# Weight quantisation in the opening: one pass on each of three engines

## The chip, the cores and the metric

The kernel runs on one core of a Trainium2 chip. The metric is the device time of one execution in microseconds (us), taken as the median of several runs. A separate profiled execution gives the rows shown below. The engines are TensorE (PE; its weight loads are PEld), VectorE (DVE), ScalarE (ACT), GpSimd (POOL) and the queues that issue DMAs (SP for most of them).

## The reference, cut to what matters

```python
def reference(x, adj, sf, weight, wgt_alpha, act_alpha, act_alpha2):
    # x (2048, 512), adj (2048, 2048), weight (512, 512), all float32
    w = (weight - mean(weight)) / std(weight, ddof=1)
    wq = round(abs(clip(w / wgt_alpha, -1, 1)) * 7) * sign(w)          # levels -7 .. 7
    xq = round(minimum(x / act_alpha, 1) * 15)
    support = relu(xq @ wq * act_delta * wgt_delta)
    sq = round(minimum(support / act_alpha2, 1) * 15)
    x1 = layernorm(x + (adj @ sq) * act_delta2)
    S = (adj + adj.T) * 0.5 + I;  d = rowsum(S) ** -0.5
    y = (adj @ (d[:, None] * S * d[None, :])) @ x1
    return layernorm(x1 + y)
```

The change touches only the first lines of the body: how the 512x512 weight becomes integers from -7 to 7, and when the x levels are made beside it.

## The kernel before, in words

Rows are cut in blocks of 128 partitions: x has NB = 16 blocks of 512 columns, the weight has FC = 4 chunks of 128 rows by 512 columns. All engines run their own hand-written program; the order inside an engine is fixed, and engines are tied by counting semaphores.

The opening, up to about 20 us:

- SyncE loads the four weight chunks into `wr`, then blocks of x into `xr`, then the adjacency into `nat`. (`wr`, `t1`, `ones`, `spike` are views of `at_lo`, `xr` is a view of `at_hi`, so these names stand in the profile. The sums of squares `wbn` are a view of `dump`.)
- TensorE keeps itself busy with transposes of the identity that nobody reads, `keep_warm(n)` (L901): 22 at first, then 9, 4, 12, 5 and 8 between the pieces of real work.
- VectorE takes `bn_stats` of each chunk (L580) and `bn_aggr` (L582, semaphore `w_mom`). TensorE sums over partitions with a matmul by ones (L910), VectorE makes minus the mean (L599, `w_step` 1) and the rest of the variance (L600, L601); a second matmul (L913) and L607 give the variance (`w_step` 4); GpSimd raises it to the power -0.5 (L333); VectorE makes the factor `wst[:, 7]` = 7 / (std * wgt_alpha) (L630, `w_step` 5).
- The weight: ScalarE adds minus the mean to each chunk (L488, `w_mean`); VectorE multiplies by the factor and takes the minimum with 7 (`scale_w`, L635, `w_top`), then the maximum with -7 and adds MAGIC = 1.5 * 2^23, which rounds to an integer (`level_w`, L640, `w_level`); ScalarE subtracts MAGIC and writes `wi` in the matmul's fp32r type (`weight_int`, L412, `wi_done`).
- The x: VectorE divides by the scale and bounds (`clip_x`, L595, `x_clip`); GpSimd multiplies by 15 and adds MAGIC (`levels`, L338, `x_int`), all blocks 0 to 5 in a row; TensorE transposes (`turn_x`, L930, four 128x128); ScalarE subtracts MAGIC (`x_hi`, L398); VectorE writes the remainder (`x_lo`, L624, `xl_done`).
- `times_w(b)` (L947) multiplies block b by the weight in eight matmuls, two for each chunk; for b = 0 each pair waits for its chunk of `wi`. Behind `times_w(0)` TensorE goes on with `turn_x(2)`. Then follow, for each block, `relu` on ScalarE (L407), `clip` on VectorE (L672) and the write of `q_u` on GpSimd (L344).

After the opening TensorE multiplies by the transposed adjacency (L991), by the normalised one (L1061) and a last time (L1084), to the end at 528 us. The adjacency's transposes (L964) lie between, with `at_high` on ScalarE (L428) and `at_low` on VectorE (L677) behind them.

VectorE's order in the opening, written out by hand:

```python
scale_w(0)
level_w(0)
scale_w(1)
level_w(1)
scale_w(2)
x_lo(0)
level_w(2)
clip_x(2, 1)
scale_w(3)
level_w(3)
x_lo(1)
clip_x(3, 1)
```

Of the kernel before, what the change touches and what calls it, by code (L numbers as in the profile page):

```python
# [10 lines left out]
ALU = mybir.AluOpType  # L11
ACT = mybir.ActivationFunctionType
# [3 lines left out]
MAGIC = 1.5 * 2.0 ** 23  # L16
# [6 lines left out]
BITS_W = 7.0  # L23
SF, ALPHA_W, ALPHA_A, ALPHA_A2 = range(4)


def build(nc, x, adj, sf, weight, wgt_alpha, act_alpha, act_alpha2, out):
    N, F = x.shape
    NB = N // P
    FC = F // P  # L30
# [18 lines left out]
    with ExitStack() as ctx:  # L49
        def sb(name, shape, dt):  # L50
            return ctx.enter_context(nc.sbuf_tensor(name, shape, dt))

        def sem(name):
            return ctx.enter_context(nc.semaphore(name))
# [14 lines left out]
        pinv = sb("pinv", [P, 4], F32)  # L69
        c1 = sb("c1", [P, 1], F32)  # L70
        k2 = sb("k2", [P, 1], F32)
        wst = sb("wst", [P, 8], F32)
# [35 lines left out]
        wr = at_lo[:, 6:6 + FC, N // 2:N].bitcast(F32)  # L108
# [24 lines left out]
        w_step = sem("w_step")  # L133
        w_stat = sem("w_stat")
        w_mom = sem("w_mom")
        w_tot = sem("w_tot")
        w_mean = sem("w_mean")
        w_top = sem("w_top")
        w_level = sem("w_level")
        wi_done = sem("wi_done")  # L140
# [178 lines left out]
        def _(pool):  # L319
# [8 lines left out]
            nc.gpsimd.affine_select(out=ident[:, :], in_=ident[:, :], compare_op=ALU.not_equal, fill=1.0,  # L328
                                    base=0, pattern=[[-1, P]], channel_multiplier=1).then_inc(ident_done, 1)

            pool.wait_ge(w_step, 4)
            pool.wait_ge(consts, 4)
            nc.gpsimd.tensor_tensor(wst[:, 6:7], wst[:, 5:6], nhalf[:, 0:1], ALU.pow).then_inc(w_tot, 1)  # L333

            def levels(b):

                pool.wait_ge(x_clip, b + 1)
                nc.gpsimd.tensor_scalar(xr[:, b, :], xr[:, b, :], BITS_A, MAGIC, ALU.mult, ALU.add).then_inc(x_int, 1)  # L338

            for b in range(6):  # L340
                levels(b)
            for b in range(NB):
                pool.wait_ge(clip_done, b + 1)
# [48 lines left out]
        def _(act):  # L392
            def x_hi(b):

                act.wait_ge(xt_done, b + 1)
                if b >= 4:
                    act.wait_ge(s1_ready, b - 3)
                nc.scalar.activation(xit[:, b % 4, 0, :], ps[:, XT[b % 3], :], ACT.Copy, bias=-MAGIC).then_inc(xh_done, 1)  # L398
# [7 lines left out]
                    act.wait_ge(par_step, 6)  # L406
                nc.scalar.activation(t1[:, b % 2, :], ps[:, b % 2, :], ACT.Relu, scale=c1[:, 0:1]).then_inc(s1_free, 1)  # L407

            def weight_int(c):

                act.wait_ge(w_level, c + 1)
                nc.scalar.activation(wi[:, c, :], wr[:, c, :], ACT.Copy, bias=-MAGIC).then_inc(wi_done, 1)  # L412

            def sum_rows(S, j, h):

# [68 lines left out]
            act.wait_ge(consts, 4)  # L484
            nc.scalar.activation(wst[:, 4:5], nhalf[:, 0:1], ACT.Copy)
            act.wait_ge(w_step, 1)
            for c in range(FC):
                nc.scalar.activation(wr[:, c, :], wr[:, c, :], ACT.Identity, bias=wst[:, 3:4]).then_inc(w_mean, 1)  # L488
            weight_int(0)
            x_hi(0)  # L490
            weight_int(1)
            x_hi(1)
            weight_int(2)
            weight_int(3)
            x_hi(2)
            sums = [3, 4, 6, 7, 9, 10, 11, 12]
            for b in range(NB):
# [73 lines left out]
        def _(dve):  # L571
            def step(s, n, ins):

                ins.then_inc(s, 1)
                dve.wait_ge(s, n)
# [13 lines left out]
            def clip_x(b, blocks):  # L589

                for g, (first, _) in enumerate(LOADS):
                    if first == b:
                        dve.wait_ge(ld_x[g], 16)
                v = xr[:, b:b + blocks, :]
                nc.vector.tensor_scalar(v, v, pinv[:, ALPHA_A:ALPHA_A + 1], 1.0, ALU.mult,  # L595
                                        ALU.min).then_inc(x_clip, blocks)
# [24 lines left out]
            def x_lo(b):  # L621

                dve.wait_ge(xh_done, b + 1)
                nc.vector.scalar_tensor_tensor(out=xit[:, b % 4, 1, :], in0=ps[:, XT[b % 3], :], scalar=-MAGIC,  # L624
                                               in1=xit[:, b % 4, 0, :].bitcast(F32), op0=ALU.add,
                                               op1=ALU.subtract).then_inc(xl_done, 1)


            dve.wait_ge(w_tot, 3)
            step(w_step, 5, nc.vector.tensor_scalar(wst[:, 7:8], wst[:, 6:7], pinv[:, ALPHA_W:ALPHA_W + 1], BITS_W,  # L630
                                                    ALU.mult, ALU.mult))

            def scale_w(c):
                dve.wait_ge(w_mean, c + 1)
                nc.vector.tensor_scalar(wr[:, c, :], wr[:, c, :], wst[:, 7:8], BITS_W, ALU.mult,  # L635
                                        ALU.min).then_inc(w_top, 1)

            def level_w(c):
                dve.wait_ge(w_top, c + 1)
                nc.vector.tensor_scalar(wr[:, c, :], wr[:, c, :], -BITS_W, MAGIC, ALU.max, ALU.add).then_inc(w_level, 1)  # L640

            def row_max(S, j, h):

# [96 lines left out]
            def degree_term(S):  # L740
# [2 lines left out]
                nc.vector.scalar_tensor_tensor(out=deg[:, :], in0=colsum[:, :, S], scalar=inv_a[:, S:S + 1],  # L743
                                               in1=deg[:, :], op0=ALU.mult, op1=ALU.add).then_inc(dg_step, 1)

            scale_w(0)
            level_w(0)
            scale_w(1)
            level_w(1)
            scale_w(2)  # L750
            x_lo(0)
            level_w(2)
            clip_x(2, 1)
            scale_w(3)
            level_w(3)
            x_lo(1)
            clip_x(3, 1)
            factors()
# [119 lines left out]
            for h in range(2):  # L878
                c = LAST[h]
# [9 lines left out]
            for h in range(2):  # L889
                c = slice(h * F // 2, (h + 1) * F // 2)  # L890
# [4 lines left out]
        def _(pe):  # L895
            pe.wait_ge(ident_done, 1)

            def keep_warm(n):

                for _ in range(n):  # L900
                    nc.tensor.transpose(ps[:, TB, 0:P], ident[:, :], ident[:, :])  # L901
# [3 lines left out]
            pe.wait_ge(ones_done, 1)  # L905
            pe.wait_ge(ld_par, 64)
            nc.tensor.matmul(ps[:, TB + 1, 0:4], ones, par[:, :], start=True, stop=True).then_inc(par_all, 1)
            keep_warm(9)
            pe.wait_ge(w_mom, 1)
            nc.tensor.matmul(ps[:, TB + 3, 0:1], ones, wst[:, 0:1], start=True, stop=True).then_inc(w_tot, 1)  # L910
            keep_warm(4)
# [216 lines left out]
```

## Time and profile before

| what | us |
|---|---|
| median of 3 runs | 529.79 |
| lowest and highest | 529.7, 530.15 |
| the profiled execution: its own time | 530.59 |
| the profiled execution: span from first to last instruction | 528.5 |
| TensorE busy in the span | 519.6 (98%) |
| VectorE, ScalarE, GpSimd busy | 313.5, 195.1, 96.9 |

The span is counted from the first to the last instruction of the profile; every time of a row is counted from the span's start. The page has the whole, the timeline lists instructions in order of time with the idle time before them and who ended it, and the list of waits sums such idle times.

### The profile page before, as it was taken

The numbers are of one execution on the slowest core, as the hardware profiler recorded it, in microseconds if no ns is written. First come the engines' busy times: TensorE is split into PE (matmuls) and PEld (weight loads), VectorE is DVE, ScalarE is ACT, GpSimd is POOL, SyncE is SP. The second block draws the span as 40 slices with busy tenths as digits, with TensorE's granted clock in tenths as the row PEclk, the third lists the DMA queues.
The fourth block names the chain that finished last, engine by engine and source line by source line (L and its number), as shares of the span: only waits on it lengthen the run. The fifth ranks groups of instructions, "written<-read, shape, count | busy, mean of one in ns | idle before, by whom it ended". The sixth has DMA issues, their size and how long they took to land.

```text
span 528.5 us, 6722 instructions
## 1 busy us (share of the span) xinstructions
PE 519.6 (98%) x2618; PEld 273.0 (52%) x2618; DVE 313.5 (59%) x469; ACT 195.1 (37%) x361; POOL 96.9 (18%) x185
## 2 busy tenths in 40 slices
PE   8999999999999999999999999999999999999996
PEld 7688656455564444444444444444444444444444
DVE  5897788987798555889879979831031211111122
ACT  3688767888773233233233233311011010010000
POOL 2554000544256463000000000000011100010001
PEclk9999999999999999999999999999999999999999
DMA  8900545958436633323323233303022111112111
GB/s 291 404 22 1 182 176 164 307 189 292 184 120 232 211 134 120 103 100 117 116 84 120 87 113 98 102 0 120 0 81 79 41 64 57 40 41 79 41 40 40
DMA packets 27240, 63.34 MB, mean 120 GB/s; under 512 B 2633, under 2 KB 2889, under 8 KB 27081
## 3 DMA queue, kind: packets, MB, share of 16 engines
q1 hardware_dynamic: 24816, 55.45, 30.9%
q0 software_dynamic: 2240, 7.34, 3.6%
q8 instruction: 20, 0.33, 0.2%
q10 hardware_dynamic: 152, 0.13, 0.1%
q14 instruction: 12, 0.09, 0.0%
HBM read 50.33 MB, written 11.53 MB: 117 GB/s over the span
## 4 chain that ended last, share of the span: by engine, by line
PE 60%; DVE 0%; POOLq 0%; DVEq 0%; issue 0%; POOL 0%
PE ps L1084 31%; PE ps L1061 28%; DVE bb L729 0%; POOLq L49 0%; DVE x1t L891 0%; DVE lnb L881 0%; DVEq L49 0%; DVE bst L884 0%; DVE mv L886 0%; POOL rv L387 0%
## 5 line engine op out<-in xcount | busy, mean ns | idle before, releaser
L1061 PE MATMUL ps<-nat,bb 128*128 128x512 f16 x768 | 166.1, 379 | 0.1
L1061 PEld LDWEIGHTS ps<-nat,bb 128*128 128x128 f16 x768 | 75.0, 98 | 91.0 <-DVE bb L729 0.6
L697 DVE SCALAR_TENSOR_TENSOR lnb<-ps,c,lnb 128x512 f32<-128x512 f32 x31 | 23.2, 747 | 130.5 <-PE ps L1084 130.3
L991 PE MATMUL ps<-q_u,at_hi 128*128 128x512 f16 x256 | 97.0, 379 | 0.0
L991 PE MATMUL ps<-q_u,at_lo 128*128 128x512 f16 x256 | 97.0, 379 | 0.0
L440 ACT ACTIVATE x1t<-lnb,rv 128x512 f32<-128x512 f32 x31 | 25.2, 811 | 173.3 <-POOL rv L360 173.3
L472 ACT ACTIVATE bb<-sa,dk 128x512 f16<-128x512 f32 x64 | 43.9, 716 | 101.9 <-DVE sa L713 57.0
L1084 PE MATMUL ps<-nat,at_hi 128*128 128x512 f16 (+2 forms) x272 | 76.7, 366 | 0.0
L1084 PE MATMUL ps<-q_u,at_hi 128*128 128x512 f16 (+2 forms) x272 | 76.7, 366 | 0.0
L729 DVE SCALAR_TENSOR_TENSOR bb<-sa,dk,bb 128x512 f16<-128x512 f32 x64 | 47.1, 763 | 31.5 <-ACT bb L472 31.2
L353 POOL TENSOR_TENSOR rv<-mv,cst 128x1 f32<-128x1 f32 x15 | 2.9, 190 | 291.1 <-DVE mv L702 291.1
L677 DVE SCALAR_TENSOR_TENSOR at_lo<-ps,s_a,at_hi 128x512 f16<-128x512 f32 x64 | 45.0, 745 | 12.9 <-ACT at_hi L428 12.9
L428 ACT ACTIVATE at_hi<-ps,s_a 128x512 f16<-128x512 f32 x64 | 43.4, 685 | 19.1 <-PE ps L964 13.7
L1084 PE MATMUL ps<-q_u,at_lo 128*128 128x512 f16 (+2 forms) x136 | 49.5, 366 | 0.0
L1084 PE MATMUL ps<-nat,at_lo 128*128 128x512 f16 (+2 forms) x136 | 49.5, 366 | 0.0
L713 DVE SCALAR_TENSOR_TENSOR sa<-at_lo,inv_a,sa 128x1024 f32<-128x1024 f16 x32 | 42.0, 1312 | 1.1
L709 DVE SCALAR_TENSOR_TENSOR sa<-at_hi,inv_a,sa 128x1024 f32<-128x1024 f16 x32 | 40.9, 1278 | 1.7 <-DMA sa<-in_adj_dram 1.7
L1084 PEld LDWEIGHTS ps<-q_u,at_hi 128*128 128x128 f16 x272 | 26.3, 98 | 29.6
L1084 PEld LDWEIGHTS ps<-nat,at_hi 128*128 128x128 f16 x272 | 26.3, 98 | 29.4
L991 PEld LDWEIGHTS ps<-q_u,at_lo 128*128 128x128 f16 x256 | 25.1, 98 | 25.5
L991 PEld LDWEIGHTS ps<-q_u,at_hi 128*128 128x128 f16 x256 | 25.1, 98 | 25.0
L645 DVE TENSOR_REDUCE rmax<-nat 128x1 f32<-128x1024 f32 x32 | 37.3, 1208 | 0.4 <-DMA nat<-in_adj_dram 0.4
(105 smaller groups left out, 480.7 us busy)
## 6 DMA issues: line engine op xcount, KB each, us to landing
nat<-in_adj_dram SPq DMA_DIRECT2D x32, 512.0 KB, 7.6
sa<-in_adj_dram SPq DMA_DIRECT2D x32, 512.0 KB, 3.6
lnb<-in_x_dram SPq DMA_DIRECT2D x16, 256.0 KB, 3.2
x_scratch<-x1t POOLq DMA_DIRECT2D x16, 256.0 KB, 2.8
lnb<-x_scratch SPq DMA_DIRECT2D x16, 256.0 KB, 2.7
out_dram<-x1t SPq DMA_DIRECT2D x15, 256.0 KB, 2.0
at_hi<-in_x_dram SPq DMA_DIRECT2D x3, 1024.0 KB, 12.8
z_scratch<-bb POOLq DMA_DIRECT2D x12, 256.0 KB, 3.7
```

The costliest lines, as they stand in the source:

```text
L428: nc.scalar.activation(at_hi[:, k, S * F:(S + 1) * F], ps[:, TB + k % 4, :], ACT.Copy, scale=s_a[:, S:S + 1], accum_out=colsum[:, k, S:S + ...
L440: nc.scalar.activation(x1t[:, i, :], ts[:, i, :], ACT.Identity, scale=rv[:, i, 1:2], bias=rv[:, i, 2:3]).then_inc(ln_out, 1)
L472: nc.scalar.activation(bb[:, n % 2, 0, kk, :], sa[:, n % 2, kk, :], ACT.Copy, scale=dk[:, k:k + 1]).then_inc(bh_done, 1)
L645: nc.vector.tensor_reduce(rmax[:, h * J + j:h * J + j + 1], nat[:, j, h * (N // 2):(h + 1) * (N // 2)], AX.X, ALU.max, apply_absolute_valu ...
L677: nc.vector.scalar_tensor_tensor(out=at_lo[:, k, S * F:(S + 1) * F], in0=ps[:, TB + k % 4, :], scalar=s_a[:, S:S + 1], in1=at_hi[:, k, S * ...
L697: nc.vector.scalar_tensor_tensor(out=ts[:, i, :], in0=src, scalar=scale, in1=xe[:, i, :], op0=ALU.mult, op1=ALU.add).then_inc(freed, 1)
L709: nc.vector.scalar_tensor_tensor(out=v, in0=at_hi[:, 2 * p:2 * p + 2, G * F:(G + 1) * F], scalar=inv_a[:, G:G + 1], in1=v, op0=ALU.mult, o ...
L713: nc.vector.scalar_tensor_tensor(out=v, in0=at_lo[:, 2 * p:2 * p + 2, G * F:(G + 1) * F], scalar=inv_a[:, G:G + 1], in1=v, op0=ALU.mult, o ...
L729: nc.vector.scalar_tensor_tensor(out=bb[:, n % 2, 1, kk, :], in0=sa[:, n % 2, kk, :], scalar=dk[:, k:k + 1], in1=bb[:, n % 2, 0, kk, :], o ...
L991: mm = nc.tensor.matmul(ps[:, m % J, :], a[:, k, m * P:(m + 1) * P], q_sb[:, k, :], start=(k == 0 and a is at_hi), stop=(k == NB - 1 and a ...
L1061: mm = nc.tensor.matmul(ps[:, u_bank(i), :], bb[:, n % 2, a, kk, j * P:(j + 1) * P], z[:, k, t, :], start=(k == 0 and a + t == 0), stop=(k ...
L1084: mm = nc.tensor.matmul(out, a[:, k, b * P:(b + 1) * P], u[:, t, c], start=(k == order[0] and a is at_hi and t == 0), stop=(k == order[-1] ...
```

## The change

The weight's two VectorE passes and its ScalarE pass are cut anew. ScalarE multiplies by the factor (`weight_scale`, semaphore `w_top`), VectorE bounds to -7 .. 7 in one pass (`bound_w`, `w_level`), and GpSimd adds and takes away MAGIC in one pass and writes `wi` (`weight_int`). The mean of chunk 3 is added on GpSimd instead of ScalarE (`w_mean_pool`). GpSimd does the four `weight_int` behind `levels(0)` and `levels(1)` and ahead of `levels(2)`. ScalarE's order becomes scale 0, scale 1, `x_hi(0)`, scale 2, scale 3, `x_hi(1)`, `x_hi(2)`. The second group of warming transposes has six instead of nine.

```diff
@@ gpsimd
+            pool.wait_ge(w_step, 1)
+            nc.gpsimd.tensor_scalar(wr[:, FC - 1, :], wr[:, FC - 1, :], wst[:, 3:4], None, ALU.add).then_inc(w_mean_pool, 1)
             pool.wait_ge(w_step, 4)
             pool.wait_ge(consts, 4)
             nc.gpsimd.tensor_tensor(wst[:, 6:7], wst[:, 5:6], nhalf[:, 0:1], ALU.pow).then_inc(w_tot, 1)
...
-            for b in range(6):
+            def weight_int(c):
+
+                pool.wait_ge(w_level, c + 1)
+                nc.gpsimd.tensor_scalar(wi[:, c, :], wr[:, c, :], MAGIC, -MAGIC, ALU.add, ALU.add).then_inc(wi_done, 1)
+
+            levels(0)
+            levels(1)
+            for c in range(FC):
+                weight_int(c)
+            for b in range(2, 6):
                 levels(b)
@@ scalar
-            def weight_int(c):
-
-                act.wait_ge(w_level, c + 1)
-                nc.scalar.activation(wi[:, c, :], wr[:, c, :], ACT.Copy, bias=-MAGIC).then_inc(wi_done, 1)
+            def weight_scale(c):
+
+                if c == FC - 1:
+                    act.wait_ge(w_mean_pool, 1)
+                else:
+                    act.wait_ge(w_mean, c + 1)
+                act.wait_ge(w_step, 5)
+                nc.scalar.activation(wr[:, c, :], wr[:, c, :], ACT.Copy, scale=wst[:, 7:8]).then_inc(w_top, 1)
...
-            for c in range(FC):
+            for c in range(FC - 1):
                 nc.scalar.activation(wr[:, c, :], wr[:, c, :], ACT.Identity, bias=wst[:, 3:4]).then_inc(w_mean, 1)
-            weight_int(0)
+            weight_scale(0)
+            weight_scale(1)
             x_hi(0)
-            weight_int(1)
+            weight_scale(2)
+            weight_scale(3)
             x_hi(1)
-            weight_int(2)
-            weight_int(3)
             x_hi(2)
@@ vector
-            def scale_w(c):
-                dve.wait_ge(w_mean, c + 1)
-                nc.vector.tensor_scalar(wr[:, c, :], wr[:, c, :], wst[:, 7:8], BITS_W, ALU.mult,
-                                        ALU.min).then_inc(w_top, 1)
-
-            def level_w(c):
+            def bound_w(c):
                 dve.wait_ge(w_top, c + 1)
-                nc.vector.tensor_scalar(wr[:, c, :], wr[:, c, :], -BITS_W, MAGIC, ALU.max, ALU.add).then_inc(w_level, 1)
+                nc.vector.tensor_scalar(wr[:, c, :], wr[:, c, :], BITS_W, -BITS_W, ALU.min, ALU.max).then_inc(w_level, 1)
...
-            scale_w(0)
-            level_w(0)
-            scale_w(1)
-            level_w(1)
-            scale_w(2)
+            bound_w(0)
+            bound_w(1)
             x_lo(0)
-            level_w(2)
+            bound_w(2)
             clip_x(2, 1)
-            scale_w(3)
-            level_w(3)
+            bound_w(3)
             x_lo(1)
             clip_x(3, 1)
@@ tensor
-            keep_warm(9)
+            keep_warm(6)
```

VectorE also no longer waits for its own factor (L630); it only counts `w_step` up to 5, which ScalarE now waits for.

## Rows read from the trace of the kernel before

**Rows 1.** The page: TensorE's busy time, granted clock by slice, the chain.
```profile
PE 519.6 (98%) x2618; PEld 273.0 (52%) x2618; DVE 313.5 (59%) x469; ACT 195.1 (37%) x361; POOL 96.9 (18%) x185
...
PEclk9999999999999999999999999999999999999999
...
PE ps L1084 31%; PE ps L1061 28%; DVE bb L729 0%; POOLq L49 0%; DVE x1t L891 0%; DVE lnb L881 0%; DVEq L49 0%; DVE bst L884 0%; DVE mv L886 0%; POOL rv L387 0%
```

**Rows 2.** TensorE's waits, whole span: us in total, times, longest us.
```profile
PE ps L947 <- ACT wi L412: 0.8, 1, 0.8
PE ps L930 <- POOL at_hi L338: 0.4, 1, 0.4
...
PE ps L964 <- DVE at_lo L677: 0.3, 1, 0.3
```

**Rows 3.** Timeline of TensorE: start us, us, engine, line, operation, count, idle before.
```profile
1.72 4.96 PE L901 MATMUL ps<-ident 128*128 128x128 f32 x22 [1.72 <-POOL ident L328]
...
6.75 1.49 PE L901 MATMUL ps<-ident 128*128 128x128 f32 x9
8.08 0.28 PE L910 MATMUL ps<-wst,at_lo 128*128 128x1 f32 x2
...
11.27 0.66 PE L930 MATMUL ps<-ident,at_hi 128*128 128x128 f32 x4 [0.40 <-POOL at_hi L338]
...
12.74 1.04 PE L901 MATMUL ps<-ident 128*128 128x128 f32 x8
14.18 1.73 PE L947 MATMUL ps<-wi,xit 128*128 128x512 f32 x6 [0.40 <-DVE xit L624]
16.72 0.73 PE L947 MATMUL ps<-wi,xit 128*128 128x512 f32 x2 [0.81 <-ACT wi L412]
17.29 0.60 PE L930 MATMUL ps<-ident,at_hi 128*128 128x128 f32 x4
```

**Rows 4.** Timeline of VectorE in the opening.
```profile
7.21 0.26 DVE L582 BATCH_NORM_AGGREGATE wst<-dump 128x2 f32<-128x24 f32 x1
...
8.40 0.16 DVE L599 TENSOR_SCALAR wst<-ps 128x1 f32<-128x1 f32 x1 [0.69 <-PE ps L910]
...
10.54 0.22 DVE L630 TENSOR_SCALAR wst<-wst,pinv 128x1 f32<-128x1 f32 x1 [0.45 <-POOL wst L333]
10.79 0.70 DVE L635 TENSOR_SCALAR at_lo<-at_lo,wst 128x512 f32<-128x512 f32 x1
11.53 0.72 DVE L640 TENSOR_SCALAR at_lo<-at_lo 128x512 f32<-128x512 f32 x1
...
14.77 0.48 DVE L635 TENSOR_SCALAR at_lo<-at_lo,wst 128x512 f32<-128x512 f32 x1
15.28 0.72 DVE L640 TENSOR_SCALAR at_lo<-at_lo 128x512 f32<-128x512 f32 x1
```

**Rows 5.** Timeline of GpSimd in the opening.
```profile
9.78 0.72 POOL L333 TENSOR_TENSOR wst<-wst,nhalf 128x1 f32<-128x1 f32 x1 [8.11 <-DVE wst L607]
10.59 0.62 POOL L338 TENSOR_SCALAR at_hi<-at_hi 128x512 f32<-128x512 f32 x1
...
11.30 0.67 POOL L338 TENSOR_SCALAR at_hi<-at_hi 128x512 f32<-128x512 f32 x1
...
14.94 0.79 POOL L338 TENSOR_SCALAR at_hi<-at_hi 128x512 f32<-128x512 f32 x1 [2.97 <-DVE at_hi L595]
```

**Rows 6.** VectorE's groups by form, 0 to 60 us: busy us, mean ns.
```profile
L624 DVE SCALAR_TENSOR_TENSOR xit<-ps,xit 128x512 fp32r<-128x512 f32 x16 | 11.0, 686 | 2.0 <-ACT xit L398 2.0
...
L672 DVE TENSOR_SCALAR at_lo<-at_lo 128x512 f32<-128x512 f32 x16 | 6.7, 420 | 2.1 <-ACT at_lo L407 2.0
```

**Rows 7.** ScalarE's groups by form, 0 to 60 us: busy us, mean ns.
```profile
L407 ACT ACTIVATE at_lo<-ps,c 128x512 f32<-128x512 f32 x16 | 11.0, 685 | 2.2 <-PE ps L947 2.2
L398 ACT ACTIVATE xit<-ps 128x512 fp32r<-128x512 f32 x16 | 9.6, 598 | 6.3 <-PE ps L930 5.9
```

**Rows 8.** Timeline of ScalarE: the four passes that add the mean.
```profile
8.59 2.56 ACT L488 ACTIVATE at_lo<-at_lo,wst 128x512 f32<-128x512 f32 x4 [4.82 <-DVE wst L599]
```

More of the change, by code:

```diff
@@ L137, in build @@
         w_mean = sem("w_mean")
+        w_mean_pool = sem("w_mean_pool")
         w_top = sem("w_top")
@@ L629, in _ @@
             dve.wait_ge(w_tot, 3)
-            step(w_step, 5, nc.vector.tensor_scalar(wst[:, 7:8], wst[:, 6:7], pinv[:, ALPHA_W:ALPHA_W + 1], BITS_W,
-                                                    ALU.mult, ALU.mult))
-            def scale_w(c):
-                dve.wait_ge(w_mean, c + 1)
-                nc.vector.tensor_scalar(wr[:, c, :], wr[:, c, :], wst[:, 7:8], BITS_W, ALU.mult,
-                                        ALU.min).then_inc(w_top, 1)
-            def level_w(c):
+            nc.vector.tensor_scalar(wst[:, 7:8], wst[:, 6:7], pinv[:, ALPHA_W:ALPHA_W + 1], BITS_W,
+                                    ALU.mult, ALU.mult).then_inc(w_step, 1)
+            def bound_w(c):
                 dve.wait_ge(w_top, c + 1)
-                nc.vector.tensor_scalar(wr[:, c, :], wr[:, c, :], -BITS_W, MAGIC, ALU.max, ALU.add).then_inc(w_level, 1)
+                nc.vector.tensor_scalar(wr[:, c, :], wr[:, c, :], BITS_W, -BITS_W, ALU.min, ALU.max).then_inc(w_level, 1)
             def row_max(S, j, h):
```

## The prediction

> **What bounds the kernel now.** I read the page first. TensorE is busy 98% of the span, and the chain that ended last is TensorE work for its whole length, two lines with 31% and 28% of the span [rows 1]. The time is TensorE's own work plus its waits. So the second view is TensorE's list of waits: after the opening it idles for less than 2 us in the whole kernel, and of this 0.8 us is for the last quantised weight chunk, 0.4 for the first levels of x, and 0.4 for the first `x_lo` [rows 2, 3]. The third view is the timeline of the opening, engine by engine [rows 3, 4, 5, 8]. The reader should see that TensorE waits four times there, last at 16.72 for `wi` chunk 3, and never again before 110 us. What this change moves is one number: when TensorE gets past `times_w(0)` and starts `turn_x(2)`, now at 17.29. Later work on the other engines is released by TensorE's progress, so I take it that an earlier `turn_x(2)` moves the whole rest by as much.
>
> The opening is a relay. `bn_aggr` ends at 7.47, but the sum over partitions (L910) starts at 8.08, because TensorE is still in its nine warming transposes [rows 3, 4]. VectorE makes the mean at 8.40, ScalarE subtracts it four times (8.59 to 11.15) [rows 8], GpSimd raises the variance to the power, done at 10.50 [rows 5], and the factor is there at 10.76 [rows 4]. From then on VectorE carries two passes for each chunk and all the x work, and is full.
>
> **What two passes on VectorE and GpSimd do to one another.** A VectorE `tensor_scalar` over 128x512 alone takes 0.42 (constants, L672) [rows 6] or 0.48 (L635 at 14.77) [rows 4]; a GpSimd pass alone takes 0.62 [rows 5]. Where they meet both are longer. L635 starts at 10.79, the GpSimd pass ends at 11.21, and L635 ends at 11.49, 0.28 behind it. GpSimd's next ends at 11.97, which is 0.48 behind L635's end; L640 ends at 12.25, again 0.28 behind. GpSimd's pass of 14.94 ends at 15.73, which is 0.48 behind the end of L635 at 15.25, and L640 ends at 16.00, 0.27 behind that [rows 4, 5]. So I work with this: whichever starts first holds the other off; a held GpSimd pass ends 0.48 after VectorE's, a held VectorE pass 0.28 after GpSimd's. `x_lo`, which reads PSUM (0.69, all alike), is not held [rows 6]. The Trainium skill says the same (SBUF — State Buffer, "Who interferes with whom"): the pair of ports that the two share is an exclusive lock, and the second one blocks fully. It speaks against this change, which puts five GpSimd passes beside VectorE's; the trace agrees by the 0.28 and 0.48 just given. With the lock my sum is 0.9 us gained; with every pass at its duration alone it would be 1.7.
>
> **The change part by part.**
>
> *Three transposes fewer.* Nine and L910 cover 6.75 to 8.08, 0.148 each. The later ones go at 0.11 ((1.04-0.27)/7) and the first at 0.22 ((4.96-0.27)/21) [rows 3]. The three removed are at the fast end: 3 x 0.11 = 0.33, and at most 0.44. L910 comes to 7.75, still behind `bn_aggr`'s 7.47, so all of the 0.33 counts.
>
> *Mean of chunk 3 on GpSimd.* It runs 8.32 to 8.94, a pass of 0.62. VectorE's first `clip_x` is held to 9.22, which just lets L607 go on time at 9.21. The power runs 9.46 to 10.18 (0.72 as before), the factor is ready at 10.44. Cost nothing, because ScalarE's fourth pass was off the path; if the hold were longer, up to 0.2 would be lost here.
>
> *ScalarE scales.* Four passes; the nearest row is L407, 0.69 with a scale out of a tile [rows 7]. Passes in a row start 0.62 apart ((2.56-0.71)/3) [rows 8]. The scales of chunks 0 and 1 end at 11.17 and 11.77. Of the x branch: levels(0) on GpSimd ends at 10.88, `turn_x(0)` runs 10.94 to 11.60, `x_hi(0)` 11.68 to 12.27. The scales of chunks 2 and 3 end at 12.88 and 13.48, `x_hi(1)` at 14.0.
>
> *VectorE bounds, once for each chunk instead of twice.* It gives up four passes, some 2 us of VectorE. *GpSimd rounds*, four passes of 0.62. It has no row with the fp32r type of `wi` as output; I take the f32 pass's 0.62 and bound it from above by twice that. With the holds:
> bound(0) is held by levels(1) (ends 11.58): ends 11.86. bound(1) ends 12.23. wi(0), held: 12.71. `x_lo(0)`: 12.31 to 13.00, so `times_w(0)` starts at 13.3, when the eight warming transposes are through, against 14.18. wi(1): 12.79 to 13.41. bound(2), held: 13.69. `clip_x(2)` ends 14.09, wi(2), held: 14.57. bound(3) waits for it: 14.85. wi(3): 14.94 to 15.56, so TensorE's last pair starts at 15.62, against 16.72 before.
>
> *What is late next.* In GpSimd's queue levels(2) now stands behind all four rounds. Before it was done at 15.73, long before TensorE wanted it at 17.29. Now it can start only at 15.64, `clip_x(3)` (held, ends 15.84) holds it, and it ends at 16.32. TensorE would be free at 15.62 + 0.57 = 16.19 and waits 0.2. `turn_x(2)` starts at 16.38, against 17.29. **The sum: 0.91 us earlier**, with 0.33 from the transposes and the rest from the shorter relay, less the new wait. Behind it levels(3) is done by 17.0 to 17.6, `turn_x(3)` wants it at 17.8; `turn_x(4)` wants levels(4) at 19.1, and it is there by 18. `relu(0)` follows `x_hi(3)`, which follows `turn_x(3)`, and moves along. ScalarE does seven passes instead of eight. No DMA is moved; SP's queue waits for the same semaphores.
>
> **From span to median.** The profiled execution has span 528.5 and time 530.59; the runs' median is 529.79. 0.9 off each: span 527.6, own time 529.7, median 528.9.
>
> **The rivals.**
>
> *VectorE keeps the lock between its passes.* `clip_x(2)` and bound(3) are back to back, with wi(2) waiting. No row of before shows who goes next in such a case. If VectorE: bound(3) ends 14.43, wi(2) 14.91, and wi(3) and `clip_x(3)` want to start within 0.03 of each other, and so do levels(2) and the two-block `clip_x(4)`. If VectorE wins both, levels(2) ends near 17.20 and `turn_x(2)` starts at 17.26: nothing gained, 529.8. If only the first, 16.68: 529.2. For it: nothing. Against: where they started in the gap (15.25), GpSimd went first [rows 4, 5].
>
> *Little is held.* With the durations alone wi(3) ends at 14.79, levels(2) at 15.49, `turn_x(2)` starts at 15.55: 1.7 gained, 528.1. Against: every meeting in the opening shows the hold. Part of it can come true, as the meetings depend on 0.1 us.
>
> *GpSimd's rounding is dearer than 0.62* (the other side). The four rounds and levels(2) form one queue. With d more for each, about 4d is added to the end of levels(2), and the gain is gone at d = 0.23; with 0.62 more (twice) the kernel is 2.5 - 0.9 = 1.6 slower, 531.4. It is slower by over 0.2% from d = 0.5 on. Against: the same kind of pass takes 0.62 whether it meets nothing in [rows 5] or before it.
>
> *The gain is lost later.* TensorE waits 0.3 us for `at_lo` at 110 us [rows 2]. If that is paced by VectorE or a transfer and not by TensorE, part is given back: 529.5. Against: these feeds hang on TensorE's turns.
>
> *The clock.* The granted clock is at 90% or more, the 2.4 GHz level, in every slice [rows 1], yet the first 22 transposes start 0.22 apart and the later ones 0.11 apart [rows 3]. TensorE's idle time between 13 and 16.4 stays about 1 us, only cut up otherwise. Should it go at half pace again for a stretch as long as the first (5 us), 2.5 us are lost: 531.4.
>
> **How the numbers follow.** 0.2% is 1.06 us, about what a measurement of this kernel can tell from no change; so "faster" begins at 528.73, close to my 528.9. Chances: the schedule above, within 0.3, 0.55, of which 0.15 lies beyond 528.73; VectorE keeps the lock 0.15; little held 0.18; dearer rounding 0.05; lost later 0.04; clock 0.03. Faster 0.15 + 0.18 = 0.33, slower 0.08, the same 0.59. The range goes from the little-held case to the one where nothing is gained, 528.1 to 530.0; outside are the two slow cases.
>
> **What would show it.** In the changed kernel's timeline: L910 starts near 7.75 and the mean near 8.07; the factor is ready near 10.4; `times_w(0)` starts near 13.3; its last pair near 15.6; `turn_x(2)` near 16.4, released by GpSimd's levels and not by `wi`. GpSimd's rounds take 0.62 or up to 0.8 where held, VectorE's bounds 0.42 or 0.7 to 0.8. TensorE's list of waits loses the 0.8 for `wi` and gains several of 0.2 to 0.4 for GpSimd. I am wrong if a round takes over 0.8 without a VectorE pass beside it, if levels(2) ends after 17.1, if TensorE waits elsewhere after 20 us by more than it did, or if the span moves otherwise than `turn_x(2)`.

## The result and the profile after

The changed kernel takes 537.65 us (median of 4 runs, 536.93 to 538.66) against 529.97 (4 runs, 529.7 to 530.63): ratio 1.0144, 95% interval 1.0125 to 1.0164. It is 7.7 us slower where 0.9 faster was forecast, and far outside the range of 528.1 to 530.0. The profiled execution has a span of 534.9 us and a time of 537.37.

The line numbers moved: of the changed kernel L333 is the mean of chunk 3 on GpSimd, L336 the power, L341 `levels`, L346 `weight_int`, L428 `weight_scale`, L617 the variance step (L601 before), L646 the factor, L651 `bound_w`, L917 and L920 the two sums by ones, L937 `turn_x`, L954 `times_w`, L1068 `times_z`.

TensorE's waits in the whole span (us in total, times, longest), to be read against [rows 2]:

```profile
PE ps L954 <- POOL wi L346: 4.0, 4, 1.3
...
PE ps L920 <- DVE wst L617: 0.6, 1, 0.6
PE ps L937 <- POOL at_hi L341: 0.5, 1, 0.5
PE ps L971 <- DVE at_lo L688: 0.4, 1, 0.4
PE ps L917 <- DVE wst L598: 0.2, 1, 0.2
```

All four pairs of `times_w(0)` now wait for the weight, and the releaser is GpSimd. The timeline of TensorE (start us, us, then what, count and the idle time before it) has where this leads, against [rows 3]:

```profile
7.54 0.38 PE L917 MATMUL ps<-wst,at_lo 128*128 128x1 f32 x2 [0.25 <-DVE wst L598]
...
14.74 0.70 PE L954 MATMUL ps<-wi,xit 128*128 128x512 f32 x2 [0.97 <-POOL wi L346]
16.70 1.22 PE L954 MATMUL ps<-wi,xit 128*128 128x512 f32 x2 [1.26 <-POOL wi L346]
19.02 1.22 PE L954 MATMUL ps<-wi,xit 128*128 128x512 f32 x2 [1.10 <-POOL wi L346]
20.91 1.22 PE L954 MATMUL ps<-wi,xit 128*128 128x512 f32 x2 [0.67 <-POOL wi L346]
21.93 1.05 PE L937 MATMUL ps<-ident,at_hi 128*128 128x128 f32 x4
...
30.50 0.60 PE L937 MATMUL ps<-ident,at_hi 128*128 128x128 f32 x4
```

`turn_x(2)` starts at 21.93 instead of 17.29, so 4.6 us are lost before it. The last row is `turn_x(6)`, which the kernel before starts at 23.91: by then it is 6.6 us. Between the two the TensorE work took 8.57 us instead of 6.62. The span grew by 6.4.

GpSimd's timeline, against [rows 5]:

```profile
8.21 1.58 POOL L333 TENSOR_SCALAR at_lo<-at_lo,wst 128x512 f32<-128x512 f32 x1 [6.55 <-DVE wst L615]
9.77 0.72 POOL L336 TENSOR_TENSOR wst<-wst,nhalf 128x1 f32<-128x1 f32 x1
10.58 1.33 POOL L341 TENSOR_SCALAR at_hi<-at_hi 128x512 f32<-128x512 f32 x2
12.27 8.59 POOL L346 TENSOR_SCALAR wi<-at_lo 128x512 fp32r<-128x512 f32 x4 [0.36 <-DVE at_lo L651]
20.93 2.72 POOL L341 TENSOR_SCALAR at_hi<-at_hi 128x512 f32<-128x512 f32 x4
```

The four rounds take 8.59 us, back to back; 2.5 (4 x 0.62) had been reckoned. The last of them takes 1.92 with VectorE idle, which the prediction had named as a sign of being wrong. The mean of chunk 3, also put at 0.62, takes 1.58. `levels`, on the same engine and the same shape, still takes 0.62. The view of line L346 alone (duration in ns: least, median, largest):

```profile
L346 POOL TENSOR_SCALAR wi<-at_lo x4: 1919/2206/2350, 12.3 to 18.9; 128x512 fp32r<-128x512 f32 x4
```

And the windows of 2 us (PE busy, PEld, DVE, ACT, POOL, then the granted clock as a share of 2.4 GHz, the DMA share and GB/s):

```profile
14.00:16.00 2.00, 0.70 (x2) 0.30 (x2) 2.00 (x6) 0.36 (x1) 2.00 (x2) 1.00 1.05 426
16.00:18.00 2.00, 1.22 (x2) 0.50 (x2) 1.16 (x4) 0.00 (x0) 2.00 (x2) 0.58 1.02 391
18.00:20.00 2.00, 0.98 (x2) 0.50 (x2) 0.00 (x0) 0.00 (x0) 2.00 (x2) 0.50 1.06 399
...
24.00:26.00 2.00, 2.00 (x8) 1.64 (x7) 0.34 (x1) 0.42 (x1) 0.00 (x0) 0.50 1.03 387
26.00:28.00 2.00, 2.00 (x11) 1.60 (x11) 1.69 (x3) 1.28 (x4) 0.69 (x1) 0.86 0.59 211
```

The clock falls to 0.50, the 1.2 GHz level, at about 16.3: that is in the second of the four waits, with one pair of matmuls between it and the first. (The mean of 0.58 from 16 to 18 gives the moment, 0.3 us at full clock and the rest at half.) It is full again at about 26.6 (0.86 from 26 to 28), when TensorE has been busy without a pause since 20.9. This is the second part of the loss.

VectorE's timeline shows the opening's first part, against [rows 4]:

```profile
8.40 0.51 DVE L617 SCALAR_TENSOR_TENSOR wst<-wst 128x1 f32<-128x1 f32 x1
...
9.46 0.61 DVE L611 TENSOR_SCALAR at_hi<-at_hi,pinv 128x512 f32<-128x512 f32 x1
10.53 0.21 DVE L646 TENSOR_SCALAR wst<-wst,pinv 128x1 f32<-128x1 f32 x1 [0.45 <-POOL wst L336]
...
13.31 0.43 DVE L651 TENSOR_SCALAR at_lo<-at_lo 128x512 f32<-128x512 f32 x1
13.65 0.48 DVE L611 TENSOR_SCALAR at_hi<-at_hi,pinv 128x512 f32<-128x512 f32 x1
14.05 0.82 DVE L651 TENSOR_SCALAR at_lo<-at_lo 128x512 f32<-128x512 f32 x1
```

The mean was there at 7.96 instead of 8.40, as the three transposes promised, but the factor is ready at 10.74 against 10.76. The last three rows are beside GpSimd's first round, which runs from 12.27 to 14.59. Two VectorE passes take 0.43 and 0.48 inside it, as long as alone; only the one that meets the round's end is held and ends 0.28 behind it. So the rule of the prediction, that the second engine waits for the whole pass of the first, holds for the fast passes from which it was read, and not throughout these slow ones.

### The profile page after: what moved, and what is told of

It reads as the page before. It is cut to its first block, busy times and chain, and to the rows that moved or that the text cites. A ratio compares the mean times of both kernels' runs of the same rounds, so it can differ in the third digit from the quotient of the medians.

```text
span 534.9 us, 6719 instructions
## 1 busy us (share of the span) xinstructions
PE 522.5 (98%) x2615; PEld 274.5 (51%) x2615; DVE 312.4 (58%) x465; ACT 194.6 (36%) x360; POOL 105.6 (20%) x190
## 4 chain that ended last, share of the span: by engine, by line
PE 92%; POOL 3%; ACT 2%; issue 2%; DVE 1%; POOLq 0%; DVEq 0%; ACTq 0%
PE ps L1091 31%; PE ps L1068 31%; PE ps L998 18%; PE ps L954 6%; PE ps L971 5%; POOL wi L346 2%; PE ps L937 1%; ACT dump L436 1%; ACT at_hi L444 1%; ACT bb L467 0%; POOL at_lo L333 0%; POOL bb L380 0%; ACT x1t L456 0%; DVE at_lo L688 0%; ACT at_lo L428 0%
## 5 line engine op out<-in xcount | busy, mean ns | idle before, releaser
L1068 PE MATMUL ps<-nat,bb 128*128 128x512 f16 x768 | 165.9, 379 | 0.0
L1068 PEld LDWEIGHTS ps<-nat,bb 128*128 128x128 f16 x768 | 75.1, 98 | 90.6 <-DVE bb L740 0.2
L954 PE MATMUL ps<-wi,xit 128*128 128x512 f32 x128 | 38.1, 434 | 4.0 <-POOL wi L346 4.0
L1091 PEld LDWEIGHTS ps<-q_u,at_hi 128*128 128x128 f16 x272 | 26.3, 98 | 29.6
```

The costliest lines, as they stand in the source:

```text
L954: mm = nc.tensor.matmul(ps[:, b % 2, :], xit[:, b % 4, t, c * P:(c + 1) * P], wi[:, c, :], start=(c + t == 0), stop=(c == FC - 1 and t == 1))
L1068: mm = nc.tensor.matmul(ps[:, u_bank(i), :], bb[:, n % 2, a, kk, j * P:(j + 1) * P], z[:, k, t, :], start=(k == 0 and a + t == 0), stop=(k ...
L1091: mm = nc.tensor.matmul(out, a[:, k, b * P:(b + 1) * P], u[:, t, c], start=(k == order[0] and a is at_hi and t == 0), stop=(k == order[-1] ...
```

## The experiments

Three theories of why a round takes 1.92 to 2.35 us: A, the pair of operations (add, add); B, the fp32r output; C, VectorE's hold on the shared path. And two of where the rest went: the clock, or the queues behind.

**e_forms: GpSimd's pass by itself.**

```diff
+nc.gpsimd.tensor_scalar(o32, src, 1.0, 0.5, ALU.mult, ALU.add)          # L42, L44; orr L46, L48; o16 L50, L52
+nc.gpsimd.tensor_scalar(o32, src, MAGIC, -MAGIC, ALU.add, ALU.add)      # L54, L56; orr L58, L60
+nc.gpsimd.tensor_scalar(o32, src, MAGIC, None, ALU.add)                 # L62, L64; mult L66, L68
+nc.gpsimd.tensor_scalar(o32, src, 1.0, -1.0, ALU.min, ALU.max)          # L70, L72
+nc.gpsimd.tensor_scalar(o32, src, col, None, ALU.add)                   # L74, L76; mult L78, L80
+nc.gpsimd.tensor_scalar(o32, src, col, 0.5, ALU.mult, ALU.add)          # L82, L84; orr L86, L88
+nc.gpsimd.tensor_scalar(o32, src, 1.0, col, ALU.mult, ALU.add)          # L90, L92
+nc.gpsimd.tensor_scalar(o32, src, 0.5, 3.0, ALU.add, ALU.mult)          # L94, L96
```

(`col` is a column of 128 values, `orr` an fp32r output.)

> A kernel of its own that computes nothing of the reference: it loads one 128x512 chunk and runs 14 forms of GpSimd's tensor_scalar over it, each twice and each waiting for the one before, with VectorE and ScalarE idle. Theory A, the pair of operations decides: constants with multiply then add take 0.62 us whatever the output type, fp32r included; add then add takes 2.1 us with either output type; a single add of a column takes about 1.6 us. Rival B, the fp32r output decides: every form with fp32r output takes 2.1 us, add then add to float32 takes 0.62. Rival C, VectorE's lock made the passes long: all 28 passes take 0.62 here.

It was executed once, with the profiler. Its timeline on GpSimd, the second of each two:

```profile
4.32 0.62 POOL L44 TENSOR_SCALAR o<-src 128x512 f32<-128x512 f32 x1
...
5.72 0.62 POOL L48 TENSOR_SCALAR orr<-src 128x512 fp32r<-128x512 f32 x1
...
9.86 1.92 POOL L56 TENSOR_SCALAR o<-src 128x512 f32<-128x512 f32 x1
...
13.87 1.92 POOL L60 TENSOR_SCALAR orr<-src 128x512 fp32r<-128x512 f32 x1
...
17.45 1.49 POOL L64 TENSOR_SCALAR o<-src 128x512 f32<-128x512 f32 x1
...
20.60 1.49 POOL L68 TENSOR_SCALAR o<-src 128x512 f32<-128x512 f32 x1
...
22.87 0.61 POOL L72 TENSOR_SCALAR o<-src 128x512 f32<-128x512 f32 x1
...
25.27 1.56 POOL L76 TENSOR_SCALAR o<-src,col 128x512 f32<-128x512 f32 x1
...
31.03 0.69 POOL L84 TENSOR_SCALAR o<-src,col 128x512 f32<-128x512 f32 x1
...
35.70 0.62 POOL L96 TENSOR_SCALAR o<-src 128x512 f32<-128x512 f32 x1
```

Theory A holds (with 1.92 for the 2.1 that had VectorE's hold in it). Same shape, same types, same engine, nothing beside it: (multiply, add), (min, max) and (add, multiply) take 0.61 to 0.62, (add, add) 1.92, a single add or multiply 1.49, and 1.56 with the operand from a column. The output type makes no difference (L44 and L48, L56 and L60), so B falls; VectorE is idle, so C falls. The size of the constants is not the cause either: `levels` adds the same MAGIC and takes 0.62. Why GpSimd takes three times as long for (add, add) no run shows. VectorE's hold explains only what lies above 1.92, up to 2.35 in the changed kernel.

**e_form_only: the changed kernel with the other pair of operations.** It leaves the rounding of the weight out.

```diff
-nc.gpsimd.tensor_scalar(wi[:, c, :], wr[:, c, :], MAGIC, -MAGIC, ALU.add, ALU.add)
+nc.gpsimd.tensor_scalar(wi[:, c, :], wr[:, c, :], 1.0, 0.0, ALU.mult, ALU.add)
```

> The changed kernel with one thing different: GpSimd's pass over the weight is times 1.0 and plus 0.0 instead of plus MAGIC and minus MAGIC. It leaves the rounding of the weight out; nothing else moves. Theory: the pair of operations alone makes the pass 0.62 instead of 1.92, and the late turn_x(2), the half clock and the loss all come from it: turn_x(2) at 16.4 to 16.9, clock full, time 530.0 to 530.6 and within 0.2% of before. Rival: part of the loss comes from ScalarE's or VectorE's new passes or from the mean on GpSimd; then the time stays over 531.5.

530.06 us against 530.12 of the kernel before, ratio 1.0000 (0.9991 to 1.0010). The whole loss of 1.4% hangs on the pair of operations in this one line. `turn_x(2)` started at 16.87. This is also the kernel that the prediction reckoned with, rounds of 0.62 and all, and its median is 0.06 us below the kernel before, where 0.9 had been forecast.

**e_fast: the same three passes with a pair that is fast.** The work is all there; only the adding of MAGIC moves to ScalarE.

```diff
-nc.scalar.activation(wr[:, c, :], wr[:, c, :], ACT.Copy, scale=wst[:, 7:8])
+nc.scalar.activation(wr[:, c, :], wr[:, c, :], ACT.Copy, bias=MAGIC, scale=wst[:, 7:8])
...
-nc.vector.tensor_scalar(wr[:, c, :], wr[:, c, :], BITS_W, -BITS_W, ALU.min, ALU.max)
+nc.vector.tensor_scalar(wr[:, c, :], wr[:, c, :], MAGIC + BITS_W, MAGIC - BITS_W, ALU.min, ALU.max)
...
-nc.gpsimd.tensor_scalar(wi[:, c, :], wr[:, c, :], MAGIC, -MAGIC, ALU.add, ALU.add)
+nc.gpsimd.tensor_scalar(wi[:, c, :], wr[:, c, :], 1.0, -MAGIC, ALU.mult, ALU.add)
```

> The changed kernel with the same three passes for each chunk, but MAGIC added on ScalarE beside the scale, VectorE bounding to MAGIC +- 7, and GpSimd doing times 1.0 and minus MAGIC into fp32r. Theory A (add then add is GpSimd's slow form): the four rounds take 0.62 to 0.8 us each instead of 2.1, turn_x(2) starts at about 16.7 instead of 21.9, the transposes keep their pace, and the time is 529.0 to 529.6, at or just below the kernel before. Rival B (fp32r output is slow): the rounds stay at 2.1 and the time stays at 537.6. Rival C (lock): rounds between 0.8 and 2.1 with VectorE passes beside them.

530.47 against 530.2, ratio 1.0004 (0.9992 to 1.0017): no change against the kernel before, and above the 529.0 to 529.6 that were expected. Its TensorE and GpSimd timelines:

```profile
15.68 0.73 PE L954 MATMUL ps<-wi,xit 128*128 128x512 f32 x2 [0.25 <-POOL wi L346]
16.45 0.66 PE L937 MATMUL ps<-ident,at_hi 128*128 128x128 f32 x4
```

```profile
13.86 0.78 POOL L346 TENSOR_SCALAR wi<-at_lo 128x512 fp32r<-128x512 f32 x1 [0.37 <-DVE at_lo L651]
15.01 0.62 POOL L346 TENSOR_SCALAR wi<-at_lo 128x512 fp32r<-128x512 f32 x1 [0.36 <-DVE at_lo L651]
15.71 3.37 POOL L341 TENSOR_SCALAR at_hi<-at_hi 128x512 f32<-128x512 f32 x4
```

The rest of the forecast's schedule came true here: last pair 15.68 (forecast 15.62), `turn_x(2)` 16.45 (16.38), span 527.5 (527.6). But the median shows none of the 0.8 us. The profiled execution was the fastest of the twelve (529.26): the spans of the twelve go from 527.5 to 529.8, with a median of 528.55, against 528.3 for the 17 of the kernel before. One thing that varies is `bn_aggr`, which waits for the weights' load: it ended at 7.28 in this profile and between 7.27 and 7.99 in the others.

The holds came as the prediction had them. GpSimd's third round, waiting while VectorE had `clip_x(2)` and the last bound back to back, went between the two: it ended at 14.65, and the last bound at 14.92, 0.27 behind. So VectorE did not keep the lock between its passes, and much was held; those two rivals fall.

**e_after: the changed kernel once more, beside the next runs.**

> The changed kernel as it is, for comparison on the same chip with the runs beside it: 536.5 to 538 by its first four runs, with the clock at half pace from about 16 to 26 us.

538.13 against 530.28, ratio 1.0159 (1.0140 to 1.0177). Its profile has the opening 0.16 us earlier than the first one (`turn_x(2)` 21.77), and a span 1.3 us longer (536.2). A wait that is not in the list of the first one, for `bb`, an operand of the matmuls by the normalised adjacency, stands in its list:

```profile
PE ps L1068 <- DVE bb L740: 1.1, 1, 1.1
```

**e_fill: TensorE kept busy in the waits.**

```diff
                     if b == 0:
+                        if c > 0:
+                            keep_warm(9)
                         pe.wait_ge(wi_done, c + 1)
```

> The changed kernel with nine warming transposes (0.11 us each, 1.0 in all) in front of each of the three later waits for a weight chunk in times_w(0); the waits are 2 us long, so they cost nothing there. Theory: 4.6 of the 7.7 us are the later turn_x(2), and 2.2 are TensorE at half clock from 16.3 to 26.5 after its short bursts; with the fill the granted clock stays full, turn_x(2) stays near 21.8, and the time falls by about 2 us to 535.5. Rival: the second loss comes from the queues behind (levels, relu) and not from the clock; then the clock is full and the time stays within 0.5 of 537.6.

535.01, ratio to before 1.0085 (1.0068 to 1.0101); 2.6 us below the changed kernel's first four runs (537.65) and 3.1 below e_after's 538.13 (another chip, on which the kernel before took 530.28 against 530.2 here). The timeline of TensorE:

```profile
21.09 0.73 PE L956 MATMUL ps<-wi,xit 128*128 128x512 f32 x2 [0.18 <-POOL wi L346]
21.80 0.66 PE L937 MATMUL ps<-ident,at_hi 128*128 128x128 f32 x4
...
28.47 0.60 PE L937 MATMUL ps<-ident,at_hi 128*128 128x128 f32 x4
```

and its windows:

```profile
16.00:18.00 2.00, 1.72 (x14) 1.35 (x13) 1.34 (x6) 0.00 (x0) 2.00 (x2) 1.00 1.04 389
18.00:20.00 2.00, 1.39 (x11) 1.02 (x10) 0.00 (x0) 0.00 (x0) 2.00 (x2) 1.00 1.05 399
```

The rounds are as slow as before and `turn_x(2)` as late, but the clock stays full and `turn_x(6)` follows 6.67 us later instead of 8.57. So 1.9 us were the clock, and 27 transposes that compute nothing win them back. Theory confirmed. Another 0.3 of the clock's cost lies ahead of `turn_x(2)`: from the start of the last pair to `turn_x(2)` it is 1.02 at half clock and 0.71 here. Where the matmuls by the normalised adjacency begin, this profile is 2.0 us ahead of the changed kernel's (196.11 against 198.15). What the medians show beyond that, 0.6 or 1.1, is not in the opening of these profiles.

**e_mean: the mean of chunk 3 on ScalarE again.**

```diff
-            pool.wait_ge(w_step, 1)
-            nc.gpsimd.tensor_scalar(wr[:, FC - 1, :], wr[:, FC - 1, :], wst[:, 3:4], None, ALU.add).then_inc(w_mean_pool, 1)
...
-                if c == FC - 1:
-                    act.wait_ge(w_mean_pool, 1)
-                else:
-                    act.wait_ge(w_mean, c + 1)
+                act.wait_ge(w_mean, c + 1)
...
-            for c in range(FC - 1):
+            for c in range(FC):
                 nc.scalar.activation(wr[:, c, :], wr[:, c, :], ACT.Identity, bias=wst[:, 3:4]).then_inc(w_mean, 1)
```

> The changed kernel with the mean of chunk 3 added on ScalarE again. Theory: that GpSimd pass (1.58 us, a single add of a column) held VectorE's scalar_tensor_tensor (0.51 instead of 0.22) and the second clip_x and GpSimd's own power, and ate the 0.33 us of the three transposes; without it the factor is ready at 10.3 to 10.4 instead of 10.74, everything behind is 0.35 earlier, and the time falls by 0.3 to 0.4 to 537.3. Rival: the power waits for something else, the factor stays at 10.7 and the time at 537.6.

535.92, 1.7 us below the changed kernel's first four runs and 2.2 below e_after (other chips), where 0.3 to 0.4 were expected: a miss in size. The mechanism is there. Counted from `bn_aggr`'s end the factor comes 2.84 us later instead of 3.26, and the variance step takes 0.22 again:

```profile
7.63 0.26 DVE L593 BATCH_NORM_AGGREGATE wst<-dump 128x2 f32<-128x24 f32 x1
...
8.81 0.22 DVE L612 SCALAR_TENSOR_TENSOR wst<-wst 128x1 f32<-128x1 f32 x1
...
10.51 0.22 DVE L641 TENSOR_SCALAR wst<-wst,pinv 128x1 f32<-128x1 f32 x1 [0.45 <-POOL wst L334]
```

But the shift also changed how VectorE's passes meet the rounds (7.97 us for the four instead of 8.59) and when the clock fell and rose: its windows show 0.99 still from 16 to 18 us and 0.80 already from 24 to 26. At the start of the matmuls by the normalised adjacency this profile is 0.9 ahead of the changed kernel's (197.22 against 198.15). How these divide among the factor, the meetings and the clock was not tried.

**e_fast_mean: both.** The diffs of e_fast and e_mean together.

> The fast form of the rounding (MAGIC added on ScalarE, GpSimd times 1.0 and minus MAGIC) and the mean of chunk 3 on ScalarE again. Theory: the single add of a column on GpSimd (1.56 us, and VectorE's 0.51 instead of 0.22 beside it) ate the 0.33 to 0.44 of the three transposes, so the factor is ready 0.3 to 0.4 earlier counted from bn_aggr's end, turn_x(2) starts at 16.0 to 16.2 with bn_aggr's end at 7.5, and the time is 0.3 to 0.4 below the kernel with the fast form alone and 0.8 to 1.2 below the kernel before. Rival: what the opening wins is lost again behind 17 us (the fast form alone started turn_x(2) 0.84 earlier in its profile and showed no gain in its median); then the time stays within 0.3 of the kernel before although turn_x(2) is 1.1 earlier.

530.07 against 530.28, ratio 0.9997 (0.9988 to 1.0006). The median is 0.2 below before, not 0.8 to 1.2, so the rival stands nearer. Its profile shows a part of it: the lead of 0.8 is whole at 191 us, and 0.4 of it is lost behind, in a longer wait for `bb`. `turn_x(2)` started at 16.46, with `bn_aggr`'s end at 7.51, 0.3 later than expected. The factor was 0.2 earlier than in e_fast, yet the last pair started at the same 15.69, since the meetings of VectorE and GpSimd fell out worse.

**e_warm: the kernel before with six warming transposes for nine.**

> The kernel before with six warming transposes instead of nine, and nothing else. Theory: L910 starts at 7.6 to 7.75 instead of 8.08, everything behind is 0.33 to 0.44 earlier and the time falls by 0.3 to 0.4, below what is called faster. Rival: the weights' load and bn_aggr vary from run to run by as much (7.27 to 7.89 for its end in the profiles so far), so that nothing is seen: within 0.2 of before.

530.56 against 530.28, ratio 1.0010 (0.9998 to 1.0022): nothing gained, and a gain of 0.3 lies outside the interval. In its profile TensorE waits for the statistics and not they for TensorE:

```profile
7.73 0.26 DVE L582 BATCH_NORM_AGGREGATE wst<-dump 128x2 f32<-128x24 f32 x1
```

```profile
8.04 0.38 PE L910 MATMUL ps<-wst,at_lo 128*128 128x1 f32 x2 [0.71 <-DVE wst L582]
```

**e_best: real work in place of warming.** On e_fast_mean:

```diff
@@ gpsimd
             levels(1)
+            levels(2)
             for c in range(FC):
                 weight_int(c)
-            for b in range(2, 6):
+            for b in range(3, 6):
@@ vector
+            clip_x(2, 1)
             bound_w(0)
...
             bound_w(2)
-            clip_x(2, 1)
             bound_w(3)
@@ tensor
             turn_x(1)
-            keep_warm(8)
+            keep_warm(2)
+            turn_x(2)
+            keep_warm(2)
...
-                if b < 2:
-                    turn_x(2 * b + 2)
+                if b == 1:
+                    turn_x(4)
```

> As e_fast_mean, with real work in place of warming: clip_x(2) goes into VectorE's empty 0.85 us before the first bound, levels(2) goes ahead of the four rounds on GpSimd, and turn_x(2) stands before times_w(0) in place of four of the eight warming transposes. Theory: the wait for levels(2) is gone (0.2), its 0.36 us of TensorE leave the path, and clip_x(2) no longer stands between two bounds (up to 0.4); times_w(1) follows times_w(0) at 16.1 at the latest and the time is 0.6 to 1.0 below e_fast_mean. Rival: levels(2) ahead of the rounds makes all four 0.7 later and the last pair starts after 16; then it is within 0.2 of e_fast_mean.

528.70 against 530.28, ratio 0.9972 (0.9964 to 0.9981): 1.6 us faster than the kernel before, 1.4 faster than e_fast_mean. TensorE's timeline:

```profile
12.80 0.60 PE L933 MATMUL ps<-ident,at_hi 128*128 128x128 f32 x4
...
13.49 1.19 PE L950 MATMUL ps<-wi,xit 128*128 128x512 f32 x4
15.03 2.25 PE L950 MATMUL ps<-wi,xit 128*128 128x512 f32 x8 [0.36 <-POOL wi L344]
17.11 0.60 PE L933 MATMUL ps<-ident,at_hi 128*128 128x128 f32 x4
```

The row of 12.80 is `turn_x(2)`, in time that was warming before. The second half of `times_w(0)` and the first of `times_w(1)` run as one, and `turn_x(3)` starts at 17.11; the kernel before starts it at 18.67. Here the 1.56 us of the opening reach the end in full.

The 1.4 against e_fast_mean are more than the 0.6 to 1.0 expected. At `turn_x(3)` the profiles are 0.77 apart (17.11 and 17.88). The other 0.7 is the wait for `bb`, which e_fast_mean's profile has and this one has not; one profile of each does not show that the new order took it away.

**e_best_nine: with nine warming transposes again.** `keep_warm(6)` becomes `keep_warm(9)`.

> The fastest kernel so far (528.7) with nine warming transposes again instead of six. Theory: bn_aggr, which waits for the weights' load, ends between 7.3 and 8.0 in the profiles, so nine transposes (to 8.08) cost 0 to 0.4 us and 0.1 to 0.3 in the median: 528.8 to 529.0. Rival: the six are worth the full 0.33 to 0.44 of the prediction; then 529.1 or more. Rival: the nine keep the clock up better and the time is not above 528.7.

528.83, ratio to before 0.9976 (0.9966 to 0.9986); between it and e_best there is no difference that these runs can tell. In its profile the nine ended before 7.47, in the kernel before at 8.08. When the transposes' pace doubles varies too: between 5 and 6 us TensorE did 12 matmuls in e_fast's profile and 6 in that of before, which did 9 only between 7 and 8. The two medians are 0.13 apart and their intervals 0.5 to each side, so a gain of 0.33 is neither shown nor excluded.

## Why the prediction was wrong

**The step that failed** is "GpSimd rounds, four passes of 0.62" with "I take the f32 pass's 0.62 and bound it from above by twice that". The passes took 2.15 on average, 3.5 times as much, and `turn_x(2)` came 4.6 us later than before instead of 0.9 earlier. The text worried about the output type (fp32r), which costs nothing, and did not look at the pair of operations: the row it took was a (multiply, add), the new line an (add, add). The bound "twice" had no row behind it. The rival "GpSimd's rounding is dearer than 0.62" named the right mechanism and the right place, and its rule (4d added, less 0.91) gives 5.2 us for d = 1.53, where 4.6 were measured at `turn_x(2)`. It had a chance of 0.05, and its price was capped at a pass of 1.24.

**The clock** was the other slow rival, with 0.03. It was taken by itself; in truth it came with the slow rounds, which leave one pair of matmuls between waits of 1 us, and in e_form_only it stayed full. It added 1.9 us behind `turn_x(2)` and 0.3 ahead of it.

**The mean of chunk 3** was put at 0.62 and "cost nothing". It took 1.58, a single add of a column, and held the variance step (0.51 for 0.22), the second `clip_x` (0.61 for 0.48) and the power. That ate the whole 0.4 us by which the mean came earlier. The (multiply, add) row was stretched over a different form here as well.

**The three transposes** came with an L917 that is 0.54 us earlier in the profile. But e_warm shows no gain in the median, and e_best_nine none that can be told. The likely reason, argued from profiles and not tried by itself, is that both ends of the sum vary: `bn_aggr` ended between 7.27 and 7.99 in the profiles, and nine transposes ended before 7.47 in one and at 8.08 in another. Taking the one profile's 7.47 and 8.08 as fixed was the error.

**What held.** That TensorE's arrival at `turn_x(2)` decides; that levels(2) behind the rounds would be the next wait; the 0.28 and 0.48 of VectorE and GpSimd holding each other off. The schedule written with 0.62 came out within 0.1 us in e_fast from the factor on. That is partly luck: L917 started at 7.33 and not at the 7.75 forecast, and from there to the factor it took 3.20 and not 2.69, so that an early start hid the mean of chunk 3. In e_form_only, where L917 started at 7.87, the same schedule has `turn_x(2)` at 16.87, only 0.4 earlier than before.

**"0.9 off each"**, the step from span to median, fails as well. Neither e_form_only (0.06 below before) nor e_fast (0.3 above) shows a gain. That an earlier `turn_x(2)` moves the rest by as much is right up to 191 us, as the table below shows. Behind that, and in the opening itself, single executions differ by more than what was to be won.

**Where the rest of the loss lies.** The matmuls by the normalised adjacency (L1061 before, L1068 changed) are the stage with the wait for `bb`. The table has its start, how that stands against the kernel before, and its length up to the first matmul of the last stage, all in us from the profiles:

| kernel | starts | against before | lasts |
|---|---|---|---|
| before | 191.53 | | 166.02 |
| e_form_only | 191.20 | -0.33 | 166.04 |
| e_fast | 190.76 | -0.77 | 165.76 |
| e_fast_mean | 190.74 | -0.79 | 166.43 |
| e_best | 190.00 | -1.53 | 165.76 |
| changed | 198.15 | +6.62 | 165.76 |
| e_after | 198.21 | +6.68 | 167.07 |
| e_fill | 196.11 | +4.58 | 166.82 |
| e_mean | 197.22 | +5.69 | 165.83 |

The last stage takes 170.9 to 171.0 in all of them. So what the opening wins or loses by `turn_x(6)` arrives at 191 us nearly unchanged, and this stage adds up to 1.3 us. Of the 7.7 us between the profiled spans of e_after and the kernel before, 4.5 are the late `turn_x(2)`, 2.2 the half clock behind it, and 1.0 this stage.

**What stays open.** Two executions of the same changed kernel differ by 1.3 us in that stage, so the wait for `bb` is not tied to the change; what makes it long or short no run isolates. Part of the changed kernel's 7.7 us in the median is also outside the span: its four runs have 2.2 to 2.8 us there, while most of the executions of the kernel before have 1.8. What in e_fast's other eleven executions took the 0.8 us of its profile is not shown.

## What to carry to other kernels

A duration belongs to the operations as well as to engine, shape and type: before work is moved to GpSimd, find a row with the same pair of operations, or measure it, and write the pass as one of the pairs that are fast. When a new term has no row, a factor is no bound, and the slowest pass at hand is none either: in the kernel before it is 1.16 us for GpSimd over 128x512 (a `tensor_tensor`, L368), and the new pass took 1.92. Such a term is to be measured first. Where TensorE would be left with short bursts between waits, count the half clock as part of the same loss, or fill the waits; better still, fill them with work that has to be done anyway.

## What the runs showed of the hardware

- GpSimd's `tensor_scalar` over 128x512: 0.62 us for (multiply, add), (add, multiply) and (min, max) with constants, 0.69 with a column in (multiply, add), 1.49 for a single add or multiply, 1.56 with a column, 1.92 for (add, add) (e_forms). A float32 or fp32r output makes no difference in (multiply, add) and (add, add), nor float16 in (multiply, add).
- ScalarE's pass with a scale from a column and MAGIC as bias takes the same as without the bias: two in a row 1.34 us in both.
- The granted clock fell to the 1.2 GHz level at about 16.3, in the second of four waits of 0.7 to 1.3 us with one pair of matmuls between each, and rose again at about 26.6, when TensorE had been busy since 20.9. With nine transposes in each of the last three waits (0.2 to 0.6 us idle were left, e_fill) it stayed at 2.4 GHz.
- A VectorE pass of one column, 0.22 us alone, took 0.51 beside a GpSimd pass when it read two operands from SBUF (L617). The Trainium skill (SBUF — State Buffer, "Who interferes with whom") says that a VectorE instruction with two SBUF inputs contends with a GpSimd instruction that reads SBUF; the 0.51 and 0.22 agree.
- Inside a slow GpSimd pass VectorE is not held throughout: in the changed kernel's first round (12.27 to 14.59) VectorE passes took 0.43 and 0.48, as alone, and the one across its end 0.82. The round took 2.33 for 1.92.
